# A decoder layer on one core: setup folded into the mixer's first steps, query pieces ahead of row norms, sums and last norm rearranged

## The chip, the cores and the metric

The kernel runs on one core of a Trainium2 chip. The metric is the device time of one execution in microseconds (us), a median over several runs. A lower number is better. All operands are fp32; products that need full precision are made of a high and a low part (fp32r), so most matrix products stand three times in the program: high by high, high by low, low by high.

## What is computed

A post-norm decoder layer over 64 sequences of 64 tokens of width 128 (4096 tokens, 32 tiles of 128 rows):

```python
# 1 mixer
u, z = split(x @ W_in.T); u = silu(conv3(u) + conv_b)
delta = softplus(u @ W_dt.T)
dA = exp(delta @ (-exp(A)).T); dBu = (delta @ B.T) * u
xs_t = dA_t * xs_(t-1) + dBu_t;  ds_t = ds_(t-1) + u_t * xs_t      # scans of 64
x = layernorm(x + ((xs @ C) * z * ds) @ W_out.T)
# 2 cross attention: 16 heads of 64, softmax over [ctx, x]
x = layernorm(x + attention(ctx, x, Wq, Wkv, Wout))
# 3 experts: top 4 of 32, each silu(x @ g) * (x @ u) @ d, and a shared expert of 512
x = layernorm(x + routed(x) + silu(x @ sg.T) * (x @ su.T) @ sd.T)
```

The attention never forms queries, keys and values of single heads: it uses the products Wq Wk^T and Wv Wout of each head (m_parts and n_parts, 16 heads of 128x128, in a high and a low part).

## The kernel before

The five engines (TensorE, ScalarE, VectorE, GpSimd, and SyncE, which issues the plain DMAs) each run one hand-written list of instructions, in order, and wait for each other on semaphores. Nothing is scheduled by a tool: a wait stops all that stands behind it on that engine.

**Setup** (`setup_phase`) is a block of its own. SyncE issues 16 weight loads and the first two loads of x (`xin`). ScalarE takes exp(A) and rounds W_in, A and B to their high parts (`_hi`), VectorE subtracts to get the low parts (`_lo`), TensorE makes eight sets of head products, of four 128x128 each, into PSUM (`setup_bank`), which ScalarE and VectorE turn into `m_parts` and `n_parts`, and then the shared expert's and the router's weights are split. No engine goes on before the block has ended.

**Mixer** (`mixer_phase`) works on eight blocks of 512 tokens: `step(k)` has a front for block k+1 (the projection `PU`, `PZ` and the convolution, Silu to `us`, `zs`, softplus, delta) and a back for block k (products with A into `PA` and B into `PB`, exp to `dA`, `dBu`, two scans `xs` and `acc`, the product with C, the gate `xcz`, output rows). `turned(k + 2)`, in the middle of step k, transposes block k+2 of `xin`, and so needs its load. Steps -1, 0 and 1 are written out, 2 to 5 are a loop, 6 and 7 are written out. SyncE's list is: the whole of x once more in rows (`xall`, 2 MB), the router bias, 16 small loads of gains and shifts, 24 stores of zeros over the rows that the experts will read (`xs_rows<-zero_rows`, 512 KB each), and only then the loads of `xin` for blocks 2 and on. The output rows, normed on ScalarE (`xall<-h,nb,rstd`), go back into `xall`.

**The bridge** is step 7 of the mixer and the first steps of attention. TensorE makes five query pieces `qT` (two PSUM banks, so that piece i needs piece i-2 evicted), ScalarE evicts them; ahead of that ScalarE has two sets of four row norms (`xall`, `kvn`), the first of which waits for `nb` of GpSimd. Then TensorE does the output rows and the first scores, VectorE their maximum (`nmx`, behind the last scan `acc`), ScalarE the exponential (`probs`).

**Experts**: GpSimd scatters tokens to `xs_rows` and, with `gather`, collects each token's four results from `y_rows` into `got`: 128 indirect DMAs, 4 for each tile, one behind the other on GpSimd. `got` holds 16 tiles, so a gather of tile i waits for the weighted sums of tile i-16.

**The shared loop** makes the shared expert for 8 groups q of four tiles: TensorE gate (`PA`) and up (`PZ`) for four chunks, and `down(q - 1)` (32 products into `PB`); ScalarE Silu (`sgs`); VectorE `hsT` for each chunk, which frees the bank that TensorE needs two chunks later, and `sh`. Between them VectorE has weighted sums (`sums(lo, n)`: 4n instructions `sh<-got,wts`) and moments (`c_st`, `c_mv`) of finished tiles. In the last part VectorE does sums, moments, reciprocal and the norm itself (`ob`) of the tiles in small sets, ScalarE only the square root (`c_sd`), SyncE the stores.

Of the kernel before, what the change touches and what calls it, by code (L numbers as in the profile page):

```python
# [96 lines left out]
def setup_phase(nc, t, w, x_steps):  # L97

    with ExitStack() as ctx:
        a = Alloc(nc, ctx)  # L100
        wqT = a.sb("wqT", [P, 8, P])
        wkvT = a.sb("wkvT", [P, 2, 8, P])
        wo = a.sb("xwout_raw", [P, 8, P])
        win, apr, bpr, sg, su = (a.sb(n, [P, HS]) for n in ("win_raw", "a_raw", "b_raw", "sgate_raw", "sup_raw"))
        rou = a.sb("router_raw", [P, E])
        a_exp = a.sb("a_exp", [P, HS])
        bank = [a.ps(f"setup_bank{i}") for i in range(8)]
        s_first, s_heads, s_rest, s_const, s_act, s_dve, s_exp, s_prod, s_hi = (
            a.sem("u_" + n) for n in ("first", "heads", "rest", "const", "act", "dve", "exp", "prod", "hi"))
        block = ctx.enter_context(nc.Block())  # L110
        flat = lambda ap: ap[:, :, :].rearrange("p a b -> p (a b)")
        first = [(win[:, :], w["W_in"]), (apr[:, :], w["A_proj"]), (bpr[:, :], w["B_proj"])]
        heads = [(flat(wqT), w["Wq"]), (wkvT[:, :, :, :].rearrange("p s c m -> p (s c m)"), w["Wkv"]),
                 (wo[:, :, :], w["Wout"].rearrange("(c p) d -> p c d", p=P))]
        rest = [(sg[:, :], w["sgate_w"]), (su[:, :], w["sup_w"]), (rou[:, :], w["router_w"]),
                (flat(t["wdtT"]), w["W_dt"]), (flat(t["woT"]), w["W_out"]), (flat(t["sdT"]), w["sdown_w"]),
                (t["cW"][:, :, :], w["C_proj"].rearrange("(c p) d -> p c d", p=P)),
                (t["conv_w"][:, :, :], w["conv_w"].rearrange("(c p) a k -> p c (a k)", p=P)),
                (t["conv_b"][:, 0:1], w["conv_b"][0:P].rearrange("(p o) -> p o", o=1)),
                (t["conv_b"][:, 1:2], w["conv_b"][P:DI].rearrange("(p o) -> p o", o=1))]  # L120
        early = [([d[:, :] for d in t["winT"]], win), ([flat(d) for d in t["aT"]], a_exp), ([flat(d) for d in t["bT"]], bpr)]
        late = [([d[:, :] for d in t["sgT"]], sg), ([d[:, :] for d in t["suT"]], su), ([t["rT"][:, i, 0:E] for i in range(2)], rou)]

        def both(ap, n):
            half, j = n % 4 // 2, n % 2
            return ap[:, 8 * half:8 * half + 8, :].rearrange("p (c j) m -> p c j m", j=2)[:, :, j, :]

        @block.sync
        def _(sp):
            for dst, src in first:  # L130
                sp.dma_start(dst, src).then_inc(s_first, 16)
            for dst, src in heads:
                sp.dma_start(dst, src).then_inc(s_heads, 16)
            for dst, src in rest:
                sp.dma_start(dst, src).then_inc(s_rest, 16)
            for j in range(2):
                sp.dma_start(t["xin"][j][:, :, :], x_steps[j]).then_inc(t["s_x"][j], 16)
            sp.wait_ge(s_rest, 16 * len(rest))

        @block.gpsimd  # L140
        def _(pl):
            pl.memset(t["ident"][:, :], 0.0).then_inc(s_const, 1)
            pl.memset(t["mhalf"][:, :], -0.5).then_inc(s_const, 1)
            pl.memset(t["eps"][:, :], EPS).then_inc(s_const, 1)
            pl.memset(t["one"][:, :], 1.0).then_inc(s_const, 1)
            pl.wait_ge(s_const, 4)
            pl.affine_select(out=t["ident"][:, :], in_=t["ident"][:, :], compare_op=ALU.not_equal, fill=1.0,
                             base=0, pattern=[[-1, P]], channel_multiplier=1).then_inc(s_const, 1)

        @block.tensor  # L150
        def _(pe):
            pe.wait_ge(s_heads, 16 * len(heads))
            for n in range(8):
                lhs, rhs = (wqT[:, :, :], wkvT[:, 0]) if n < 4 else (wkvT[:, 1], wo[:, :, :])
                half, j = n % 4 // 2, n % 2
                for i in range(4):
                    c = 4 * half + i
                    last = pe.matmul(bank[n][:, i * P:i * P + P], lhs[64 * j:64 * j + 64, c, :], rhs[64 * j:64 * j + 64, c, :],
                                     start=True, stop=True)
                last.then_inc(s_prod, 1)  # L160

        @block.scalar
        def _(act):
            act.wait_ge(s_first, 16 * len(first))
            act.activation(a_exp[:, :], apr[:, :], ACT.Exp).then_inc(s_exp, 1)
            act.activation(early[0][0][0], early[0][1][:, :], ACT.Copy).then_inc(s_act, 1)
            act.wait_ge(s_exp, 1)
            for dst, src in early[1:]:
                act.activation(dst[0], src[:, :], ACT.Copy).then_inc(s_act, 1)
            for n in range(8):  # L170
                act.wait_ge(s_prod, n + 1)
                act.activation(both(t["m_hi"] if n < 4 else t["n_hi"], n), bank[n][:, :].rearrange("p (c m) -> p c m", m=P), ACT.Copy,
                               scale=DH ** -0.5 if n < 4 else 1.0).then_inc(s_hi, 1)
            act.wait_ge(s_rest, 16 * len(rest))
            for dst, src in late:
                act.activation(dst[0], src[:, :], ACT.Copy).then_inc(s_act, 1)

        @block.vector
        def _(dve):
            def low(i, dst, src):  # L180
                dve.wait_ge(s_act, i + 1)
                dve.tensor_tensor(dst[1], src, dst[0].bitcast(F32), ALU.subtract).then_inc(s_dve, 1)
            for i, (dst, src) in enumerate(early):
                low(i, dst, src[:, :])
            for n in range(8):
                dve.wait_ge(s_prod, n + 1)
                dve.wait_ge(s_hi, n + 1)
                src = bank[n][:, :].rearrange("p (c m) -> p c m", m=P)
                if n < 4:
                    dve.scalar_tensor_tensor(out=both(t["m_lo"], n), in0=src, scalar=DH ** -0.5,  # L190
                                             in1=both(t["m_hi"], n).bitcast(F32), op0=ALU.mult, op1=ALU.subtract).then_inc(s_dve, 1)
                else:
                    dve.tensor_tensor(both(t["n_lo"], n), src, both(t["n_hi"], n).bitcast(F32), ALU.subtract).then_inc(s_dve, 1)
            for i, (dst, src) in enumerate(late):
                low(3 + i, dst, src[:, :])
# [1755 lines left out]
```

## Time and profile before

| | |
|---|---|
| median of 3 runs | 1028.63 us (1028.40 to 1028.79) |
| the profiled execution, its own time | 1029.24 us |
| its span (first to last instruction) | 1027.4 us |
| mean granted TensorE clock | 0.959 of full speed |
| busy: TensorE, VectorE, ScalarE, GpSimd | 895.9, 717.0, 620.9, 493.1 us |
| chain that ended last, by engine | TensorE 46%, GpSimd 14%, VectorE 12%, issue 11%, ScalarE 9%, SyncE's queue 4% |

The profile gives the time of every instruction of one execution, in us from the span's start, and for each stretch of idle time of an engine what released it. PE is TensorE, PEld its weight loads, DVE VectorE, ACT ScalarE, POOL GpSimd, SPq SyncE's queue; L268 is line 268 of the program. The chain that ended last is followed back from the end, at each step to what released it. PEclk is the granted clock of TensorE, 1.00 being 2.4 GHz and 0.50 being 1.2 GHz.

### The profile page before, as it was taken

Reading aid. Unit: us, or ns where it says so; the run is one execution under the profiler, and the core shown is the slowest. Engines: PE = TensorE matmul, PEld = TensorE weight load, DVE = VectorE, ACT = ScalarE, POOL = GpSimd, SP = SyncE. Lnnn points to the kernel's source line nnn. Section 1 sums busy time; section 2 is a strip of 40 time slices with the busy share of each in tenths; the row PEclk is TensorE's granted clock in tenths of the full one; section 3 lists DMA queues with packets and bytes.
Section 4 is the critical chain, followed back from the end, with each engine's and each line's share of the span. In section 5 each row is a group of like instructions: output and inputs, shape, how many; then the busy total and the mean of one; then the engine's idle time right before and its main releaser. Section 6 shows DMA issues by size and latency. Waiting matters only on the chain.

```text
span 1027.4 us, 19677 instructions
## 1 busy us (share of the span) xinstructions
PE 895.9 (87%) x5992; PEld 753.6 (73%) x5992; DVE 717.0 (70%) x1757; ACT 620.9 (60%) x1799; POOL 493.1 (48%) x573
## 2 busy tenths in 40 slices
PE   3729999789999999999999899999879979999970
PEld 3416666578888788887887778777669969987860
DVE  3328899946667777677777877767787536785568
ACT  3628888658777677776777667766435535543310
POOL 1000100536433444334443778776557757777772
PEclk9779999989999999999999999999999989999995
DMA  6790010000000000000000032000447757872222
GB/s 201 249 353 22 10 31 1 12 11 11 11 1 12 10 10 10 0 10 11 12 11 2 24 106 78 24 24 27 131 120 216 222 174 191 218 185 52 52 76 76
DMA packets 86918, 77.07 MB, mean 75 GB/s; under 512 B 8768, under 2 KB 76736, under 8 KB 85952
## 3 DMA queue, kind: packets, MB, share of 16 engines
q1 hardware_dynamic: 78656, 59.43, 19.3%
q0 software_dynamic: 8192, 16.79, 5.8%
q8 instruction: 34, 0.56, 0.2%
q14 instruction: 36, 0.29, 0.1%
HBM read 38.44 MB, written 35.65 MB: 72 GB/s over the span
## 4 chain that ended last, share of the span: by engine, by line
PE 46%; POOL 14%; DVE 12%; issue 11%; ACT 9%; SPq 4%; DMA 1%; DVEq 0%; ACTq 0%; POOLq 0%
POOL xs_rows L573 9%; PE PZ L1032 6%; PE PB L878 6%; PE PA L1024 6%; PE PU L996 5%; PE PB L1058 4%; SPq L268 3%; POOL pnorm L1393 3%; PE PB L1117 2%; PE PA L1137 2%; PE PZ L1137 2%; PE PZ L1109 2%; PE PU L1147 2%; PE PA L1109 2%; ACT probs L1236 2%
## 5 line engine op out<-in xcount | busy, mean ns | idle before, releaser
L1236 ACT ACTIVATE probs<-PA,nmx 128x128 f32<-128x128 f32 x512 | 181.6, 368 | 152.6 <-DVE nmx L1611 152.2
L1393 POOL TENSOR_TENSOR pnorm<-probs,rec 128x512 f32<-128x512 f32 x128 | 134.2, 1048 | 229.9 <-DVE rec L1654 229.5
L579 POOL DMA_INDIRECT got<-y_rows,rows x128 | 125.0, 977 | 45.5 <-issue 37.5
L573 POOL DMA_INDIRECT xs_rows<-xall,rows x128 | 126.5, 989 | 42.2 <-issue 33.7
L1032 PE MATMUL PZ<-pT,kvtok 128*128 128x512 f32 x256 | 133.0, 601 | 13.1 <-DVE pT L1639 13.0
L878 PE MATMUL PB<-lat_hi,m_parts 128*128 128x256 f32 x492 | 139.5, 346 | 4.6 <-DVE lat_lo L1599 4.3
L1024 PE MATMUL PA<-kvT,qT 128*128 128x128 f32 x1024 | 134.8, 275 | 0.0
L1639 DVE COPY pT<-PB 128x512 f32<-128x512 f32 x128 | 88.2, 689 | 58.5 <-PE PB L1058 57.6
L1024 PEld LDWEIGHTS PA<-kvT,qT 128*128 128x128 f32 x1024 | 125.3, 191 | 0.5 <-issue 0.5
L996 PE MATMUL PU<-oT_hi,n_parts 128*128 128x256 f32 x512 | 122.4, 302 | 1.1 <-DVE oT_lo L1617 1.0
L1611 DVE TENSOR_REDUCE nmx<-PA 128x4 f32<-128x512 f32 x128 | 87.6, 684 | 50.3 <-PE PA L1024 50.1
L878 PEld LDWEIGHTS PB<-lat_hi,m_parts 128*128 128x128 f32 x492 | 84.2, 188 | 31.8 <-issue 19.6
L1236 ACT ACTIVATION_READ_ACCUMULATOR probs<-PA,nmx 128x1 f32 x512 | 104.8, 205 | 0.0
L996 PEld LDWEIGHTS PU<-oT_hi,n_parts 128*128 128x128 f32 x512 | 87.6, 189 | 2.7 <-DVE oT_lo L1617 2.2
L1617 DVE TENSOR_TENSOR oT_lo<-PZ,oT_hi 128x512 fp32r<-128x512 f32 x127 | 86.5, 681 | 0.7 <-ACT oT_hi L1250 0.2
L1058 PE MATMUL PB<-ident,pnorm 128*128 128x128 f32 x512 | 77.7, 274 | 5.8 <-POOL pnorm L1393 5.7
L1250 ACT ACTIVATE oT_hi<-PZ 128x512 fp32r<-128x512 f32 x128 | 79.2, 619 | 4.9 <-PE PZ L1032 4.9
L1137 PE MATMUL PA<-x,w_now 128*128 128x128 f32 x384 | 75.7, 279 | 0.3 <-DVE w_now L1717 0.3
L1137 PE MATMUL PZ<-x,w_now 128*128 128x128 f32 x384 | 75.3, 278 | 0.0
L882 ACT ACTIVATE qT<-PB 128x512 f32<-128x512 f32 x123 | 75.1, 611 | 0.0
L996 PE MATMUL PU<-oT_lo,n_parts 128*128 128x256 f32 x256 | 71.9, 281 | 0.0
L878 PE MATMUL PB<-lat_lo,m_parts 128*128 128x256 f32 x246 | 69.0, 280 | 0.0
(250 smaller groups left out, 2006.5 us busy)
## 6 DMA issues: line engine op xcount, KB each, us to landing
xs_rows<-zero_rows SPq DMA_DIRECT2D x24, 512.0 KB, 5.6
xj<-xs_rows SPq DMA_DIRECT2D x48, 256.0 KB
y_rows<-yj SPq DMA_DIRECT2D x48, 256.0 KB, 2.4
xin<-in_x_dram SPq DMA_DIRECT2D x8, 256.0 KB, 4.2
raw<-in_ctx_dram SPq DMA_DIRECT2D x32, 64.0 KB, 2.3
raw<-xall SPq DMA_DIRECT2D x32, 64.0 KB, 2.1
xs_rows<-xall,rows POOLq DMA_INDIRECT x128
w<-in_L_ffn_gate_w_dram SPq DMA_DIRECT2D x2, 1024.0 KB, 6.4
```

The costliest lines, as they stand in the source:

```text
L573: pl.indirect_dma_start(xs_rows[g][:, :], bass.IndirectOffsetOnAxis(ap=rows[:, k, i:i + 1], axis=0), xall[:, i, :], None).then_inc(s_sc[g] ...
L579: pl.indirect_dma_start(got[:, i % GT * TOPK + k, :], None, y_rows[:, :], bass.IndirectOffsetOnAxis(ap=rows[:, k, i:i + 1], axis=0)).then_ ...
L878: last = pe.matmul(dst[:, j * AT:j * AT + AT], l, r, start=(m == 0), stop=(m == 2))
L996: last = pe.matmul(psN[:, 0:AT], l, r, start=(hd + j == 0 and m == 0), stop=(hd + j == HEADS - 1 and m == 2))
L1024: last = pe.matmul(psS[u % 2][:, c * P:c * P + P], qT[g][:, b, 2 * c:2 * c + 2, :].rearrange("p h q -> p (h q)"), kvT[p2][:, b * P:b * P + ...
L1032: pe.matmul(psO[u % 2][:, :], kvtok[p2][:, u % AB, :], pt[u % 2][:, :], start=True, stop=True).then_inc(s_O, 1)
L1058: last = pe.transpose(psT[:, c * P:c * P + P], pn[u % 2][:, c, :], t["ident"][:, :])
L1137: last = pe.matmul(dst[j % 2][:, i * P:i * P + P], ws[j * G4 + i][:, lo:lo + P], x4[j % 2][:, i * P:i * P + P], start=True, stop=True)
L1236: act.activation(pr[u % 2][:, c, :], psS[u % 2][:, c * P:c * P + P], ACT.Exp, bias=nmx[u % 2][:, c:c + 1], accum_out=sm[u % 2][:, c:c + 1] ...
L1393: pl.tensor_tensor(pn[u % 2][:, :, :], pr[u % 2][:, :, :], rec[u % 2][:, :].rearrange("p (c o) -> p c o", o=1).broadcast_to([P, 4, P]), AL ...
L1611: dve.tensor_reduce(nmx[u % 2][:, :], psS[u % 2][:, :].rearrange("p (c m) -> p c m", m=P), AX.X, ALU.max, negate=True).then_inc(s_mx, 1)
L1639: dve.tensor_copy(pt[u % 2][:, :], psT[:, :]).then_inc(s_ptc, 1)
```

## The change

There are four parts.

1. `setup_phase` is gone. Its work stands in the lists of the mixer: SyncE's loads are in a new order, with the loads of block 0 and of W_in first, and go straight on into `xall`; the splits of W_in, A and B are in step -1, the head products 0 to 3 at the end of step -1 on TensorE (`head_product`) and in step 0 on ScalarE and VectorE (`head_high`, `head_low`), the head products 4 and 5 at the end of step 0 and in step 1, 6 and 7 within step 1, the last splits at the end of step 1. Head products use the mixer's own banks `PZ` and `PB`.
2. In step 7 ScalarE evicts the five query pieces ahead of the row norms.
3. Sums of ten tiles (16 to 25) stand in the shared loop, two tiles each behind q = 3, 4, 5, ahead of `shared` in q = 6, and behind q = 7; before, those of four tiles (16 to 19) stood behind q = 6 and 7. Gathers are waited for in smaller lots.
4. The last norm is on ScalarE: VectorE makes `c_nb` = -mean x reciprocal, and ScalarE writes `ob` = scale x `sh` + bias. The sets are 16, 10, 2, 3 and 1 tiles.

```diff
 def mixer_phase(nc, ctx, t, w, x, xall, xs_rows, bank):
+    temp = Fixed(nc, ctx, EARLY_AT)
+    first_loads = [(win[:, :], w["W_in"]), (t["conv_w"][:, :, :], w["conv_w"].rearrange("(c p) a k -> p c (a k)", p=P)),
...
+    def head_product(pe, n):
+        if n == 0:
+            pe.wait_ge(s_heads, 16 * len(head_loads))
+            pe.wait_ge(s_zs, 1)
+        if n == 4:
+            pe.wait_ge(s_dBu, 1)
+        if n >= 4:
+            pe.wait_ge(s_low, 3 + n - 1)
...
+    def head_high(act, n):
+        act.wait_ge(s_prod, n + 1)
...
+    def head_low(dve, n):
+        dve.wait_ge(s_prod, n + 1)
+        dve.wait_ge(s_hi, n + 1)
...
     def sync(sp, lead):
+        sp.dma_start(xin[0][:, :, :], x_steps[0]).then_inc(s_x[0], 16)
+        for dst, src in first_loads:
+            sp.dma_start(dst, src).then_inc(s_first, 16)
+        for dst, src in second_loads:
+            sp.dma_start(dst, src).then_inc(s_second, 16)
+        sp.dma_start(xin[1][:, :, :], x_steps[1]).then_inc(s_x[1], 16)
+        for dst, src in head_loads:
+            sp.dma_start(dst, src).then_inc(s_heads, 16)
+        for dst, src in rest_loads:
+            sp.dma_start(dst, src).then_inc(s_rest, 16)
         sp.dma_start(xall[:, :, :], x.rearrange("(t p) d -> p t d", p=P)).then_inc(s_xall, 16)
...
+            if early and k == 1:
+                head_product(pe, 6)
+                head_product(pe, 7)
             if back:
...
+            if early and k == 0:
+                head_product(pe, 4)
+                head_product(pe, 5)
...
+            if not front:
+                for i in range(lead["pieces"]):
+                    lead["query_turned"](act, i)
             if late:
                 normal_rows(act, k)
             if not turn:
                 lead["rows"](act, k - (MS - 2))
-            if not front:
-                for i in range(lead["pieces"]):
-                    lead["query_turned"](act, i)
...
-LOTS = [(16, 4), (20, 4), (24, 4), (28, 3), (31, 1)]
+LOTS = [(16, 2), (18, 2), (20, 2), (22, 2), (24, 4), (28, 3), (31, 1)]
+ENDS = [(0, 16), (16, 10), (26, 2), (28, 3), (31, 1)]
...
+        def norms(number, lo, n):
+            act.wait_ge(s_cnb, number + 1)
+            for i in range(lo, lo + n):
+                act.activation(ob[:, i, :], sh[:, i, :], ACT.Identity, bias=c_nb[:, i:i + 1], scale=c_rs[:, i:i + 1]).then_inc(s_ob, 1)
+        for number, (lo, n) in enumerate(ENDS):
             root(lo, n)
+            norms(number, lo, n)
...
+            if q == 6:
+                sums(22, 2)
             if q > SH0:
                 shared(q - 1)
             if q in (4, 5):
                 moments(8 * (q - 4), 8)
-            if q >= 6:
-                sums(*SETS[GT // 4 + q - 6])
+            if q == 3:
+                dve.wait_ge(s_w, 6)
+            if 3 <= q <= 5:
+                sums(10 + 2 * q, 2)
+            if q == 7:
+                sums(24, 2)
...
+        for number, (lo, n) in enumerate(ENDS):
+            if lo > GT:
                 sums(lo, n)
+            if number:
+                scales(number - 1, *ENDS[number - 1])
+                moments(lo, n)
+        scales(len(ENDS) - 1, *ENDS[-1])
```

SyncE's list where the block of setup ended (`xin` is x of blocks 0 and 1, `xall` all rows of x). Before:

```order
L135 DMA cW<-in_L_attn_C_proj_dram 128x2x256
L135 DMA conv_w_sb<-in_L_attn_conv_w_dram 128x2x3
L135 DMA conv_b_sb<-in_L_attn_conv_b_dram 128x1 x2
L137 DMA xin<-in_x_dram 128x4x128 x2
L99 UNCONDITIONAL_BRANCH
L1882 UNCONDITIONAL_BRANCH
L262 DMA xall<-in_x_dram 128x32x128
L264 DMA rbias<-in_L_ffn_router_bias_dram 128x32
```

Of the change, the same place:

```order
L234 DMA sgate_raw<-in_L_ffn_sgate_w_dram 128x512
L234 DMA sup_raw<-in_L_ffn_sup_w_dram 128x512
L234 DMA router_raw<-in_L_ffn_router_w_dram 128x32
L234 DMA sdT<-in_L_ffn_sdown_w_dram 128x512
L235 DMA xall<-in_x_dram 128x32x128
L237 DMA rbias<-in_L_ffn_router_bias_dram 128x32
```

The two branches, where the queue waited for the end of the block, are gone; the loads ahead of `xall` are the same ones in another order.

TensorE's list of the change at the end of step 0 and the start of step 1 (L329 transposes `xin`, L277 is the product with C, L142 a head product, L339 the projection, L369 the product with A):

```order
L329 MATMUL PU<-ident,xin 128x128 x4
L277 MATMUL PZ<-xs,cW 128x512 x4
L142 MATMUL PB<-xwout_raw,wkvT 128x128 x8
L339 MATMUL PU<-xT_hi,winT_hi 128x512
L339 MATMUL PU<-xT_lo,winT_hi 128x512
L339 MATMUL PU<-xT_hi,winT_lo 128x512
L339 MATMUL PU<-xT_hi,winT_hi 128x512
L339 MATMUL PU<-xT_lo,winT_hi 128x512
L339 MATMUL PU<-xT_hi,winT_lo 128x512
L142 MATMUL PB<-xwout_raw,wkvT 128x128 x8
L369 MATMUL PA<-delta_hi,aT_hi 128x512
```

Before, the same rows stand there without the two of L142, which were in the block of setup.

VectorE's list in the shared loop of the change, from the eviction of group 3 to that of group 4 (L1747 and L1753 write `sh`, L1740 is `hsT`). Before, the two rows of L1753 are not there:

```order
L1747 TENSOR_TENSOR sh<-PB,sh 128x512
L1840 BN_STATS c_st<-sh 128x6 x8
L1845 BN_AGGR c_mv<-c_st 128x2 x8
L1753 SCALAR_TENSOR_TENSOR sh<-got,wts,xall 128x128 x2
L1753 SCALAR_TENSOR_TENSOR sh<-got,wts,sh 128x128 x6
L1740 TENSOR_TENSOR hsT_64<-sgs_107,PZ 128x512
L1740 TENSOR_TENSOR hsT_64<-sgs_108,PZ 128x512
L1733 TENSOR_TENSOR sx_lo_104<-PB,sx_hi_102 128x512
L1740 TENSOR_TENSOR hsT_64<-sgs_107,PZ 128x512
L1740 TENSOR_TENSOR hsT_64<-sgs_108,PZ 128x512
L1747 TENSOR_TENSOR sh<-PB,sh 128x512
```

The two rows stand ahead of the `hsT` of the next group, and so are what TensorE's third chunk waits behind.

## Rows read from the trace of the kernel before

**Rows 1.** The chain that ended last, 69 to 82 us: start us, duration us, what.
```profile
69.24 6.12 DMA xin<-in_x_dram
76.52 4.84 PE PZ L301 x8
```

**Rows 2.** SyncE's queue, 10 to 70 us: start, duration, line, what it issues.
```profile
10.77 1.82 SPq L137 DMA_DIRECT2D xin<-in_x_dram  x2
22.58 0.90 SPq L262 DMA_DIRECT2D xall<-in_x_dram  x1
23.52 5.54 SPq L264 DMA_DIRECT2D rbias<-n_L_ffn_router_bias_dram  x1
...
40.17 28.67 SPq L268 DMA_DIRECT2D xs_rows<-zero_rows  x24
```

**Rows 3.** TensorE, ScalarE, VectorE, 75 to 84 us; last, in brackets, idle before and its releaser.
```profile
75.41 1.11 PE L353 MATMUL PU<-ident,xin 128*128 128x128 f32 x4 [17.99 <-DMA xin<-in_x_dram]
81.23 1.23 ACT L470 ACTIVATE delta_hi<-delta 128x512 fp32r<-128x512 f32 x2 [0.76 <-DVE delta L499]
82.65 0.50 PE L382 MATMUL PA<-delta_hi,aT_hi 128*128 128x512 f32 x1
83.11 1.22 DVE L346 TENSOR_TENSOR xcz<-PZ,zs 128x1024 f32<-128x1024 f32 x1
```

**Rows 4.** Stretches: us, then PE, PEld, DVE, ACT, POOL busy, PEclk, DMA share, GB/s.
```profile
60.00:75.00 15.00, 0.00 (x0) 0.00 (x0) 1.22 (x1) 0.00 (x0) 0.00 (x0) 0.57 1.01 369
935.00:939.00 4.00, 3.70 (x11) 2.96 (x12) 2.13 (x4) 1.20 (x2) 3.08 (x4) 0.62 0.20 48
952.00:962.00 10.00, 10.00 (x65) 8.86 (x64) 4.13 (x6) 3.00 (x5) 7.56 (x8) 1.00 0.22 54
```

**Rows 5.** ScalarE and VectorE in the block of setup.
```profile
15.69 0.60 ACT L172 ACTIVATE m_parts<-setup_bank 128x512 fp32r<-128x512 f32 x1 [0.42 <-PE setup_bank L158]
15.37 0.69 DVE L190 SCALAR_TENSOR_TENSOR m_parts<-setup_bank,m_parts 128x512 fp32r<-128x512 f32 x1 [0.32 <-ACT m_parts L172]
```

**Rows 6.** The bridge, 201 to 215 us, four engines.
```profile
201.38 2.22 POOL L317 TENSOR_TENSOR nb<-mn,rstd 128x4 f32<-128x4 f32 x1
203.64 1.65 ACT L308 ACTIVATE xall<-h,nb,rstd 128x128 f32<-128x128 f32 x4 [5.54 <-POOL nb L317]
207.37 0.58 PE L878 MATMUL PA<-lat_hi,m_parts 128*128 128x256 f32 x1 [5.52 <-ACT qT L882]
204.91 2.29 DVE L546 TENSOR_TENSOR_SCAN acc<-keep,gx 128x1024 f32<-128x1024 f32 x1
214.78 0.69 DVE L1611 TENSOR_REDUCE nmx<-PA 128x4 f32<-128x512 f32 x1 [7.59 <-PE PA L1024]
```

**Rows 7.** GpSimd's gathers, 933 us to the last.
```profile
933.16 2.31 POOL L579 DMA_INDIRECT got<-y_rows,rows  x1 [0.30 <-issue]
1008.24 0.95 POOL L579 DMA_INDIRECT got<-y_rows,rows  x1 [0.31 <-issue]
```

**Rows 8.** TensorE and VectorE in the shared loop, 935 to 966 us.
```profile
935.30 0.50 PE L1109 MATMUL PZ<-sx_hi,suT_hi 128*128 128x512 f32 x1 [2.39 <-DVE hsT L1680]
964.89 1.25 DVE L1680 TENSOR_TENSOR hsT<-sgs,PZ 128x512 f32<-128x512 f32 x2
965.79 0.40 PE L1109 MATMUL PZ<-sx_hi,suT_hi 128*128 128x512 f32 x1
```

**Rows 9.** VectorE and ScalarE from 981 us to the end.
```profile
981.88 2.19 DVE L1693 SCALAR_TENSOR_TENSOR sh<-got,wts,sh 128x128 f32<-128x128 f32 x8
995.38 0.69 DVE L1687 TENSOR_TENSOR sh<-PB,xall 128x512 f32<-128x512 f32 x1 [1.90 <-PE PB L1117]
996.27 4.19 DVE L1788 TENSOR_SCALAR ob<-sh,c_mv,c_rs 128x128 f32<-128x128 f32 x16
1021.08 0.30 ACT L1345 ACTIVATE c_sd<-c_mv,eps 128x3 f32<-128x3 f32 x1 [4.60 <-DVE c_mv L1785]
1024.77 0.35 DVE L1788 TENSOR_SCALAR ob<-sh,c_mv,c_rs 128x128 f32<-128x128 f32 x1
```

More of the change, by code:

```diff
@@ L94, in sb @@
         return self.at(name, shape, place, dt)
[L97 to L195, printed above, removed]
@@ new lines, in four_heads, with head_bank @@
+    def four_heads(ap, n):
+        half, j = n % 4 // 2, n % 2
+        return ap[:, 8 * half:8 * half + 8, :].rearrange("p (c j) m -> p c j m", j=2)[:, :, j, :]
+    def head_bank(n):
+        return (PZ if n < 2 else PB)[:, n % 2 * MT:n % 2 * MT + MT]
+    def head_product(pe, n):
[6 more added lines that the diff above has]
+            pe.wait_ge(s_low, 3 + n - 1)
+        lhs, rhs = (wqT[:, :, :], wkvT[:, 0]) if n < 4 else (wkvT[:, 1], wo[:, :, :])
+        half, j = n % 4 // 2, n % 2
+        for i in range(4):
+            c = 4 * half + i
+            last = pe.matmul(head_bank(n)[:, i * P:i * P + P], lhs[64 * j:64 * j + 64, c, :], rhs[64 * j:64 * j + 64, c, :],
+                             start=True, stop=True)
+        last.then_inc(s_prod, 1)
@@ L406, in step @@
                 turned(k + 2, par)
+            if early and k == -1:
+                for n in range(4):
+                    head_product(pe, n)
             if back and front:
+                if early and k == 0:
+                    pe.wait_ge(s_rest, 16 * len(rest_loads))
                 state_rows(pe, k, front)
@@ L429, in step @@
                                    bias=t["conv_b"][:, c:c + 1], scale=t["conv_w"][:, c, 1:2]).then_inc(s_tap, 1)
+            if early and k == 0:
+                for n in range(4):
+                    head_high(act, n)
+            if early and k == 1:
+                head_high(act, 6)
+                head_high(act, 7)
             if not front:
@@ L517, in step @@
                                              in1=d[:, :, 0:SEQ - 1], op0=ALU.mult, op1=ALU.add).then_inc(s_cr, 1)
+            if early and k == -1:
+                split_low(dve, 1)
+                split_low(dve, 2)
+            if early and k == 0:
+                for n in range(4):
+                    head_low(dve, n)
+            if early and k == 1:
+                head_low(dve, 6)
+                head_low(dve, 7)
             if not turn:
@@ L562, in step @@
                 gate_rows(dve, k, par)
+            if early and k == 1:
+                for i in range(3, 6):
+                    split_low(dve, i)
         steady(dve, step)
-    sems = dict(dBu=s_dBu, xcz=s_xcz, h=s_h, x1=s_x1, zr=s_zr, gain=s_gain, op=s_op, gains=16 * len(loads), y=s_y, acc=s_acc)
+    sems = dict(const=s_const, dBu=s_dBu, xcz=s_xcz, h=s_h, x1=s_x1, zr=s_zr, gain=s_gain, op=s_op, gains=16 * len(loads), y=s_y, acc=s_acc)
     rest = dict(output_rows=output_rows, state_rows=state_rows, normal_rows=normal_rows, row_scales=row_scales, row_stats=row_stats,
```

131 lines of the change are left out of this document (99 added, 32 removed).

## The prediction

> **What bounds the kernel now.** I read the chain of work that ended last first, then each engine's timeline around the places that the change touches, then the stretches. The whole is not bound by one engine: it is a row of stages that hand over to each other, so a gain in one stage is passed on whole, if the stage's last wait really ends sooner. Three places matter.
>
> *Start.* The chain runs through SyncE's stores of zeros, then the load of block 2, which lands 6.12 us after its issue at 69.24 [rows 1]. TensorE has by then stood idle for 17.99 us [rows 3]. So up to 75.4 us no engine's arithmetic decides, but SyncE's list: `xall` at 22.58, 5.54 us of waiting at `rbias` behind it, 16 small loads, and 24 stores in 28.67 us from 40.17 on [rows 2]. In the stretch from 60 to 75 us DMA is busy all the time (share 1.01, 369 GB/s) and TensorE does nothing [rows 4]: the stores run at the speed of the DMA engines, and nothing in the change touches that. What the block of setup costs is therefore only the time for which it holds SyncE's list: its last issue ends at 10.77 + 1.82 = 12.59, and `xall` goes out at 22.58.
>
> *Bridge.* VectorE stands idle for 7.59 us until 214.78, because TensorE waited 5.52 us for a query piece's bank, because ScalarE had waited 5.54 us for `nb` of GpSimd and did eight row norms before it evicted [rows 6].
>
> *End.* VectorE is the last engine: after the eviction of the last group (995.38) it norms 16 tiles in 4.19 us, and goes on without a gap with sums, moments and norms until 1024.77 + 0.35 = 1025.12 [rows 9]. The gathers end sooner, at 1008.24 + 0.95 = 1009.2 [rows 7].
>
> **Start, worked out.** The loads ahead of `xall` are the same; without the block `xall` can be issued at about 12.6, 10.0 us sooner. That is the upper bound. But it then queues behind loads that have not landed: these 17 are 4.9 MB, at the 369 GB/s of [rows 4] 13.3 us, and with about 2.5 us of start they are done at about 16. `rbias` got free 29.06 - 22.58 = 6.5 us after the issue of `xall`; 16 + 6.5 = 22.5 is the late bound (6.6 us sooner than 29.06). Some of the 6.5 is the start of a transfer, which overlaps, so I take the middle: 8.3 us. The load of block 2 lands at about 67.1. Is TensorE there? Its steps -1 and 0 start about 15 us sooner, and the moved work up to there (six sets of head products at most 1.02 us each by ScalarE's rhythm of 0.60 and 0.42 idle, [rows 5]) is far less than this and the 18 us of idle time. So splits of A and B, head products 0 to 3 and their evictions cost nothing; without the idle time they would be some 6 us.
>
> Behind the load the cover is gone, and here the change adds work. Before, the product with A starts 82.65 - 75.41 = 7.24 us after the transposes [rows 3]. Now TensorE does head products 4 and 5 (about 1.1 us) after the product with C (4.84, at the lower clock level, [rows 1]), and 6 and 7 wait for `head_low` 4 and 5, which stand on VectorE behind `xcz`. That ends at 84.33 - 75.41 = 8.9; two lows at 0.6 to 0.69 [rows 5] end at 9.6 and 10.2, and product 7 at 10.8. The product with A stands behind it: **3.5 us** later, and `dA`, on ScalarE, and the rest of the step with it. ScalarE's four evictions of 0.60 lie in these waits (its `delta_hi` ends at 82.46, 7.05 after the transposes, [rows 3]). The last splits (three on each engine, at most 1.4 us) I take at 0.3, since ScalarE and VectorE each have short waits in the next step. Net: 8.3 - 3.5 - 0.3 = **4.5 us**; bounds 6.6 - 3.5 - 1.4 = 1.7 and 10.0 - 3.5 = 6.5.
>
> **Bridge.** ScalarE evicts as soon as the pieces come (the first at about 201.1), 0.6 to 0.8 us each, all five by about 204.9; TensorE makes the other three at once, at the full clock. Then four `xall` (1.65) and four `kvn` (as long): until about 208.1. TensorE's output rows and first scores are done by 207.1. VectorE's `acc` ends at 204.91 + 2.29 = 207.20 [rows 6], so `nmx` runs at 207.3 instead of 214.78, and the first exponential starts at 208.1, behind `kvn`, instead of 215.47. **7.4 us**. What is late next is `acc` and `kvn`, together. The row norms end 1.2 us later than now; the load of the next rows waits for them and has 20 us. If GpSimd's gain on the second `kvn` delays something, 5.5.
>
> **Loop.** Behind group 3 and behind group 4 VectorE now does moments and two tiles' sums, 2.19 us for eight instructions [rows 9], ahead of the next `hsT`. That was at 964.89 and TensorE's third chunk, which waits for it, at 965.79 [rows 8]. Now the first `hsT` ends at 964.89 + 2.19 + 0.69 = 967.8: TensorE waits about 1.9 us, twice: 3.8. Sums behind q = 3 have the length that moments have later without a wait, behind q = 6 they lie in the wait for `down`, behind q = 7 they replace others: nothing. A wait has a second price: after 2.39 us of idle time at 935.30 [rows 8] the granted clock of the next 4 us was 0.62, between the levels of 2.4 and 1.2 GHz, where it is 1.00 otherwise [rows 4], which cost 0.38 x 4 = 1.5 us. For gaps of 1.9 us I count it once of two. The loop ends 5.3 us later, with the last group evicted at 1001.4.
>
> **End.** A norm on ScalarE costs what `xall<-h,nb,rstd` does, 1.65 / 4 = 0.41 us [rows 6], against 0.26 on VectorE: 16 are 6.6 us. Then each set waits for the one ahead on ScalarE, since the square root stands behind its norms: root 0.30 [rows 9], reciprocal and `c_nb` about 0.4. Chain from 1001.4: 0.5 + 6.6, then 0.7 + 4.1, 0.7 + 0.9, 0.7 + 1.3, 0.7 + 0.4 = 16.6, and 1.0 where VectorE is still at sums: 1019.1 against 1025.1. **6.0 us**. So ScalarE is the new bound of the end. VectorE alone would be done sooner.
>
> The gathers: GpSimd's gather took 2.31 us instead of 0.95 while VectorE did 16 sums [rows 7], 1.36 us more. Two more sets of sums than before fall into the time of the gathers, so the last ends at about 1010.6, and its tile's data some 2 us later; the chain above needs it at 1013. Beside it: the Trainium skill, SBUF — State Buffer, Who interferes with whom, says that a VectorE instruction with two SBUF inputs and a GpSimd instruction that reads SBUF shut each other out. By that rule the two sets could hold the gathers for all their 4.4 us.
>
> **Sum.** 4.5 + 7.4 + 6.0 = 17.9. Span 1027.4 - 17.9 = 1009.5; the profiled execution had 1029.24, 1.84 more, and stood 0.6 above the median: **1010.7 us**, 17.9 below 1028.63.
>
> **Rivals.**
> - *No lateness in the loop* (0.13): if VectorE's sums run behind others without TensorE waiting, the end gains 5.3 more until the last tile's gather binds: 1010.6 + 2, four sums 1.5, last set 2.5 makes 1016.6, 8.5 instead of 6.0. 1008.2. Against it: [rows 8] leave 0.2 us of slack for 2.19.
> - *The queue does not move* (0.10): `xall` and `rbias` take what the block took before, and the front loses its 3.8: 1028.6 - 13.4 + 3.8 = 1019.0; half of it 1015.
> - *Gathers held* (0.08): GpSimd is locked out for the whole of the two sets, and for the sums of 28 to 30 too (3.2): last gather at 1009.2 + 7.6, end 6.5 later, 1023.3: 1014.9.
> - *Bridge not reached* (0.04): the first scores wait for something else than the pieces; gain 1 instead of 7.4: 1017.
> - *Slower* (0.03): TensorE's clock stays at the lower level from the first wait in the loop. A group of 9.6 us, nearly all products [rows 4], would take about 17 us. Three groups cost 22 us more, five 37: 1028.6 - 17.9 + 37 = 1048. It decides from 2.4 groups on. Against it: after 935 the clock was back within 7 us.
>
> **Chances.** Forecast 0.62. The range holds the bounds: all good, 6.5 + 7.4 + 8.5 = 22.4 gives 1006.2, a little less if the end's last sets are shorter; all bad, 1.7 + 5.5 + 3.5 = 10.7 gives 1017.9. I take 1003 to 1018. What can be told from no change here is about 0.2%, 2 us: faster 0.94, the same 0.02, slower 0.04.
>
> **What would show it.** `xall` issued at 12 to 13 and block 2 landed at 65 to 69; the product with A 10 to 11 us after those transposes; from there to step 7 the same intervals. First `nmx` 7 us sooner relative to the last `acc`'s start, with no wait on TensorE for `qT`. In the shared loop two waits of 1.5 to 2 us of TensorE for `hsT`, in the groups after 3 and 4. At the end ScalarE without gaps longer than 1 us between `ob`, last gather within 2 us of its old place relative to the first. It is wrong if the load of block 2 is not the last to come, if the head products cost more than 5 us, or if the gathers end last.

## The result, and the profile after

The changed kernel takes 1019.23 us (median of 4 runs, 1016.51 to 1020.50), against 1028.71 (1028.40 to 1029.42) for the kernel before: ratio 0.990, 95% interval 0.988 to 0.992. It is faster by 9.5 us where 17.9 were forecast, and lies above the range of 1003 to 1018. Its runs spread over 4.0 us. The profiled execution is the fastest of the four (1016.51, span 1014.7), so even there 5.8 us of the forecast are missing, and another 2.7 between it and the median.

First the places that the forecast named. SyncE's queue after (start, duration, line, what it issues) answers to [rows 2]:

```profile
13.09 0.89 SPq L235 DMA_DIRECT2D xall<-in_x_dram  x1
31.95 28.63 SPq L241 DMA_DIRECT2D xs_rows<-zero_rows  x24
```

TensorE in steps 0 and 1 (L329 transposes, L142 head products 6 and 7, L369 the product with A) answers to [rows 3]:

```profile
66.70 1.12 PE L329 MATMUL PU<-ident,xin 128*128 128x128 f32 x4 [29.19 <-DMA xin<-in_x_dram]
76.26 1.75 PE L142 MATMUL PB<-xwout_raw,wkvT 64*128 64x128 f32 x16 [0.22 <-DVE n_parts L159]
77.95 0.50 PE L369 MATMUL PA<-delta_hi,aT_hi 128*128 128x512 f32 x1
88.37 0.60 PE L329 MATMUL PU<-ident,xin 128*128 128x128 f32 x4
```

Block 2 is transposed at 66.70 instead of 75.41, 8.7 us sooner (8.3 forecast). The product with A comes 11.25 us after it instead of 7.24: 4.0 us (3.5 forecast). Block 3 is transposed at 88.37; before, that was at 93.06. So 4.7 us were in hand at this place, and the term of the start was right up to here. But VectorE's last scan in step 7, and the maximum of the first scores behind it, stand so:

```profile
205.77 2.29 DVE L594 TENSOR_TENSOR_SCAN acc<-keep,gx 128x1024 f32<-128x1024 f32 x1
208.09 0.69 DVE L1671 TENSOR_REDUCE nmx<-PA 128x4 f32<-128x512 f32 x1
```

Against [rows 6] the scan is 0.86 us *later* (204.91 before). The bridge did its part: from that scan's start to `nmx` it is 2.32 us instead of 9.87, 7.55 us (7.4 forecast). The 4.7 us of the start were lost between 93 and 205 us, in steps 2 to 7, whose lists the change leaves as they were but for the bridge. Four engines, in step 2 and from step 6 to 7 (a row's last bracket is the engine's idle time before it):

```profile
97.33 0.68 DVE L166 TENSOR_TENSOR sgT_lo<-sgate_raw,sgT_hi 128x512 fp32r<-128x512 f32 x1
103.28 0.37 DVE L303 BATCH_NORM_AGGREGATE mv<-st 128x2 f32<-128x6 f32 x4
104.94 2.29 DVE L585 TENSOR_TENSOR_SCAN xs<-dA,dBu 128x1024 f32<-128x1024 f32 x1
105.29 1.93 POOL L293 TENSOR_TENSOR nb<-mn,rstd 128x4 f32<-128x4 f32 x1
107.38 1.65 ACT L284 ACTIVATE xall<-h,nb,rstd 128x128 f32 x4 [2.15 <-POOL nb L293]
...
181.38 2.29 DVE L585 TENSOR_TENSOR_SCAN xs<-dA,dBu 128x1024 f32<-128x1024 f32 x1
181.56 2.10 POOL L293 TENSOR_TENSOR nb<-mn,rstd 128x4 f32<-128x4 f32 x1
183.70 1.65 ACT L284 ACTIVATE xall<-h,nb,rstd 128x128 f32<-128x128 f32 x4 [2.03 <-POOL nb L293]
...
193.47 0.64 PE L369 MATMUL PA<-delta_hi,aT_hi 128*128 128x512 f32 x1 [2.92 <-DVE delta_lo L538]
```

And the stretch of step 7 (columns as in [rows 4]):

```profile
192.00:196.00 4.00, 2.53 (x6) 2.00 (x7) 3.90 (x8) 3.27 (x5) 0.00 (x0) 0.71 0.08 20
```

The kernel before in step 2, and below that in step 6, for comparison:

```profile
106.67 0.37 DVE L327 BATCH_NORM_AGGREGATE mv<-st 128x2 f32<-128x6 f32 x4
108.30 1.23 DVE L532 TENSOR_TENSOR dBu<-PB,us 128x1024 f32<-128x1024 f32 x1 [1.26 <-PE PB L362]
108.69 0.20 POOL L317 TENSOR_TENSOR nb<-mn,rstd 128x4 f32<-128x4 f32 x1
109.61 2.29 DVE L537 TENSOR_TENSOR_SCAN xs<-dA,dBu 128x1024 f32<-128x1024 f32 x1
```

```profile
183.98 0.20 POOL L317 TENSOR_TENSOR nb<-mn,rstd 128x4 f32<-128x4 f32 x1
184.17 2.29 DVE L537 TENSOR_TENSOR_SCAN xs<-dA,dBu 128x1024 f32<-128x1024 f32 x1 [0.47 <-DVE dBu L532]
```

`nb` is four numbers a row and takes GpSimd 0.20 us. Where it starts after VectorE's scan `xs` has started, it does not end before the scan does: 105.29 + 1.93 = 107.22, and the scan ends at 104.94 + 2.29 = 107.23; again 181.56 + 2.10 = 183.66, and 181.38 + 2.29 = 183.67. ScalarE's row norms stand behind `nb`, and wait 2.15 and 2.03 us. Before, `nb` of step 2 began 0.92 us ahead of the scan, because VectorE had to wait 1.26 us for TensorE ahead of `dBu`. Now that wait is gone, since VectorE comes late itself: it works without a gap from `dBu` of step 1 on, and the splits at 97.33 take 1.31 us of it, just what the wait was. They push the moments (`mv`) and so `nb`, while `dBu` and the scan follow at once: `mv` stands 1.66 us ahead of the scan instead of 2.94.

In step 6 the order was close before as well: `nb` began 0.19 us ahead of the scan, and VectorE had stood idle for 0.47 us. In the changed kernel that idle time is gone and `nb` begins 0.18 us behind the scan. Why the 0.47 us are gone the rows do not show. In step 7 TensorE then stands idle for 2.92 us, and its granted clock is 0.71 over the stretch shown, where before it was idle for 1.23 us and the clock stayed at 1.00.

From the scan `xs` of step 2 to that of step 3 it is 20.81 us instead of 18.55, from that of step 6 to that of step 7 20.80 instead of 17.15. These are 2.3 and 3.65 us; 0.4 come back in step 5, and so 4.7 us in hand became 0.86 of loss.

The rest of the trace, TensorE and VectorE in the shared loop, then the last gather and the last norm, which answers to [rows 7 to 9]:

```profile
962.01 0.50 PE L1164 MATMUL PZ<-sx_hi,suT_hi 128*128 128x512 f32 x1 [1.75 <-DVE hsT L1740]
973.63 0.51 PE L1164 MATMUL PZ<-sx_hi,suT_hi 128*128 128x512 f32 x1 [1.75 <-DVE hsT L1740]
993.46 0.69 DVE L1747 TENSOR_TENSOR sh<-PB,xall 128x512 f32<-128x512 f32 x1 [1.70 <-PE PB L1172]
1001.94 0.95 POOL L630 DMA_INDIRECT got<-y_rows,rows  x1 [0.30 <-issue]
1010.59 0.49 ACT L1405 ACTIVATE ob<-sh,c_nb,c_rs 128x128 f32<-128x128 f32 x1 [0.42 <-DVE c_nb L1893]
```

Two waits of 1.75 us for `hsT`. The periods of these groups are 11.62 and 11.63 us instead of 9.61: 4.0 us (3.8 forecast), and here the granted clock stays at 1.00 behind both. The last eviction ends at 994.15 and the last norm at 1011.08, 16.9 us (17.7 forecast). Counted from the first gather (845.41 before, 838.80 after), the last norm ends 7.4 us sooner; 1.3 of these go again where the last store takes 3.6 us to the end of the span instead of 2.3. That is 6.1 where the forecast had 6.0.

### The profile page after: what moved, and what is told of

Its sections match the earlier page's. It is cut to its first block, busy times and chain, and to the rows that moved or that the text cites. A ratio compares the mean times of both kernels' runs of the same rounds, so it can differ in the third digit from the quotient of the medians.

```text
span 1014.7 us, 19668 instructions
## 1 busy us (share of the span) xinstructions
PE 894.3 (88%) x5990; PEld 751.6 (74%) x5992; DVE 706.5 (70%) x1726; ACT 631.5 (62%) x1827; POOL 493.1 (49%) x573
## 4 chain that ended last, share of the span: by engine, by line
PE 46%; issue 20%; POOL 13%; DVE 11%; ACT 9%; DMA 1%; DVEq 0%; ACTq 0%; POOLq 0%
POOL xs_rows L624 7%; PE PZ L1087 6%; PE PB L933 6%; PE PA L1079 6%; PE PU L1051 5%; PE PB L1113 4%; POOL pnorm L1453 3%; PE PA L1192 3%; PE PZ L1192 3%; PE PB L1172 3%; PE PU L1202 2%; PE PZ L1164 2%; ACT probs L1291 2%; PE PA L1164 2%; DVE nmx L1671 1%
## 5 line engine op out<-in xcount | busy, mean ns | idle before, releaser
L1291 ACT ACTIVATE probs<-PA,nmx 128x128 f32<-128x128 f32 x512 | 181.6, 368 | 149.6 <-DVE nmx L1671 149.1
```

The lines of the kernel that those rows point to most:

```text
L1291: act.activation(pr[u % 2][:, c, :], psS[u % 2][:, c * P:c * P + P], ACT.Exp, bias=nmx[u % 2][:, c:c + 1], accum_out=sm[u % 2][:, c:c + 1] ...
```

## The experiments

**Theories.** *Lock*: GpSimd's `nb` and VectorE's scan, which reads two operands from SBUF, shut each other out; the loss of the mixer is `nb` held in steps 2 and 6 and the falls of TensorE's clock behind it. *Work*: head products and splits simply cost more than was counted. *End*: the loss and the spread lie in the loop and behind it. Each run was timed beside runs of the kernel before, whose median was 1029.5 to 1029.6 us in all three sets (9 to 17 runs, spread over 2 to 4 us); the ratios are to these.

**The changed kernel again.** No edit.

> The changed kernel once more, unchanged, for a second trace and for its spread (1016.5 to 1020.5 in four runs, where the kernel before spread 1.0 us). Theory A (lock): GpSimd's nb (0.20 us long when free) falls behind the start of VectorE's scan xs and is held until it ends, about 2 us, in some of the mixer's steps, by chance of some tenths of a us; the second trace then differs from the first in which steps have a nb of 1.9 to 2.1 us, and its total by about 2 us for each. Theory B (work): the head products and splits themselves cost more than counted; then both traces show the same steps and the same total within 0.5 us. Theory C (end): the spread lies behind 900 us.

1017.77 us (1016.63 to 1019.84, 5 runs), ratio 0.989 (0.987 to 0.991). In this trace `nb` is held in the same two steps (1.92 and 2.10 us), so the chance is not in which `nb` is held. It is in what follows. TensorE in step 2, and its stretches:

```profile
116.91 0.79 PE L339 MATMUL PU<-xT_hi,winT_hi 128*128 128x512 f32 x1 [3.03 <-DVE h L316]
```

```profile
116.00:120.00 4.00, 3.09 (x7) 2.48 (x8) 3.83 (x6) 2.18 (x4) 0.00 (x0) 0.54 0.00 0
120.00:124.00 4.00, 4.00 (x12) 3.10 (x11) 3.75 (x12) 1.16 (x2) 0.14 (x1) 0.61 0.00 0
```

Both traces have an idle time of 3.0 us at this place (before: 0.77). In the first the clock stayed at 1.00; here it is 0.54 and 0.61 of full speed over 8 us, near the lower level of 1.2 GHz, and from the scan of step 2 to that of step 3 it is 2.85 us more (the scan `acc` of step 7 at 209.00 instead of 205.77; this run took 1018.87). So between these two traces the difference is the clock's, and the held `nb` gives it the occasion. In step 7 the clock fell in both. The shared loop has the same chance: behind the second wait for `hsT` the clock falls here, and that group takes 13.20 us instead of 11.63.

```profile
975.53 0.50 PE L1164 MATMUL PZ<-sx_hi,suT_hi 128*128 128x512 f32 x1 [1.75 <-DVE hsT L1740]
975.00:979.00 4.00, 3.47 (x11) 2.77 (x12) 2.29 (x4) 1.20 (x2) 3.09 (x4) 0.68 0.21 56
```

Over its nine runs the median of the changed kernel is 1018.0.

**The scan waits for nb.**

```diff
                 at_least(dve, s_gx, k)
+                if late:
+                    dve.wait_ge(s_rstd, 2 * (k - 1))
                 dve.tensor_tensor_scan(xs[:, :], dA[:, :], dBu[:, :], 0.0, ALU.mult, ALU.add).then_inc(s_xs, 1)
```

> The changed kernel, and VectorE's scan xs waits in the steps that norm rows until GpSimd has written nb, so that nb can't fall into the scan. Theory A: every nb is 0.20 to 0.5 us long, ScalarE's 2.15 us in step 2 and 2.03 us in step 6 are gone, and so is the fall of TensorE's clock in step 7 (1.6 us): 1016.5 of the profiled run becomes about 1011, the median of 1019.2 about 1011 to 1012, with a spread under 1 us. Theory B: no gain, 0.3 to 0.5 us a step lost by the later scan, 1019 to 1021.

1012.38 us (1011.97 to 1013.33), ratio 0.984 (0.982 to 0.985). A wait *added* to the changed kernel makes it 5.4 us faster and its spread 1.4 us. GpSimd in steps 2 and 6, and step 7's stretch:

```profile
105.55 0.20 POOL L293 TENSOR_TENSOR nb<-mn,rstd 128x4 f32<-128x4 f32 x1
180.08 0.20 POOL L293 TENSOR_TENSOR nb<-mn,rstd 128x4 f32<-128x4 f32 x1
```

```profile
192.00:196.00 4.00, 3.86 (x17) 2.82 (x15) 3.93 (x19) 1.01 (x1) 1.88 (x5) 1.00 0.02 4
```

All `nb` take 0.20 us, the clock is 1.00, the last scan starts at 201.38, 3.5 us ahead of [rows 6], and `nmx` at 203.70. This bears out the theory of the lock, and speaks against that of work: no work was taken away. What is left to the forecast of 1010.7 is 1.7 us.

**Setup work in the idle time.** Head products 4 to 7 and the last splits, with their parts on ScalarE and VectorE, before the transposes of block 2:

```diff
+            if early and k == 0:
+                for n in range(4, 8):
+                    head_product(pe, n)
             if turn:
                 turned(k + 2, par)
```

> The changed kernel with head products 4 to 7 and the last three splits done in step 0 before the transposes of block 2, where all engines wait for its load for 27 us. If the work behind the load costs 4.0 us (product with A 11.25 instead of 7.24 us after the transposes) and the splits push VectorE's moments late: the transposes of block 3 come 4.0 us sooner after those of block 2, and nb of step 2 is short again: 4.0 + 2.2 = 6.2 us less, 1013, by theory A, where step 6 remains a chance of 2 us and more on either side. Theory B: the same 4 us and no more for nb, 1015.

1010.46 us (1009.92 to 1011.67), ratio 0.982 (0.981 to 0.984). Block 3 is transposed 18.38 us after block 2, as before the change (17.65) and unlike after it (21.67). GpSimd in steps 2 and 6:

```profile
101.03 0.20 POOL L293 TENSOR_TENSOR nb<-mn,rstd 128x4 f32<-128x4 f32 x1
176.30 2.10 POOL L293 TENSOR_TENSOR nb<-mn,rstd 128x4 f32<-128x4 f32 x1
```

`nb` of step 2 is free again. That of step 6 is not, so the splits in step 1 are not what holds it. The time is below what either theory gave (1013 and 1015). The gain, 7.3 us against the other run of the changed kernel, is 3.3 of placement and 2.2 of `nb`; the rest, 1.8, fits the fall of the clock in step 2, which has no occasion any more (TensorE waits 0.76 us there). The run moves head products and splits together, and no run moves the splits alone.

**Sums ahead of the eviction.**

```diff
+            if 3 <= q <= 6:
+                sums(10 + 2 * q, 2)
             if q > SH0:
                 shared(q - 1)
             if q in (4, 5):
                 moments(8 * (q - 4), 8)
-            if 3 <= q <= 5:
-                sums(10 + 2 * q, 2)
```

> The changed kernel with the sums of tiles 16 to 21 ahead of the eviction of the shared group (shared) instead of behind it, where VectorE waits 2.81 us for the down product. The two waits of TensorE for hsT (2.0 us each) should be gone: the last group's eviction 4.0 us sooner after the first gather, and the end 4.0 us sooner as long as the last gather (1001.94, landing about 1005) does not bind; ScalarE's chain of norms then ends about 1007. Expected 1015.2. If the waits of TensorE come from the moments alone, nothing changes.

1019.25 us (1017.48 to 1020.22), ratio 0.990 (0.989 to 0.992): nothing. Yet both waits for `hsT` are gone, and from the first gather to the last eviction it is 149.1 us instead of 154.7. What it gained VectorE waits for at the end:

```profile
1002.16 3.24 DVE L1753 SCALAR_TENSOR_TENSOR sh<-got,wts,sh 128x128 f32<-128x128 f32 x12 [3.61 <-DMA got<-y_rows,rows]
```

The row waits 3.61 us for the data of a gather, and another 1.13 stand ahead of the last tile's sums. The gathers take 163.6 us from first to last here, 163.1 in the changed kernel and 162.8 before: they are one chain, and the last norm ends 7.5 us behind its last issue here and 9.1 in the changed kernel. Counted from the first gather, the last norm ends at 171.1 us here, and at 172.3 and 173.2 in the two traces of the changed kernel; and the last store ends the span 5.5 us after it, where it was 3.6 and 2.6. To the end of the span it is 175.2 to 176.6 us in all eight traces that end with parts 3 and 4 as the change has them, whether the last eviction begins 149.1 or 155.7 us after the first gather. So the lateness in the loop, which the forecast priced at 5.3 us and placed rightly, cost almost nothing, since the gathers would have taken its place. The theory of the end falls with it.

**One part alone.** The kernel before with the bridge's swap, part 2 of the diff ahead of the prediction:

> The kernel before with one edit: in step 7 ScalarE evicts the query pieces ahead of the row norms. The prediction's term is 7.4 us (7.55 measured between the last scan acc and nmx in the changed kernel): 1029 becomes 1021.5. If the bridge's gain needs the rest of the change, or is given back before the experts, less than 5.

1021.63 us (1021.35 to 1022.84), ratio 0.992 (0.991 to 0.994): 8.0 us.

```profile
200.43 2.22 POOL L317 TENSOR_TENSOR nb<-mn,rstd 128x4 f32<-128x4 f32 x1
203.95 2.29 DVE L546 TENSOR_TENSOR_SCAN acc<-keep,gx 128x1024 f32<-128x1024 f32 x1
206.30 0.69 DVE L1611 TENSOR_REDUCE nmx<-PA 128x4 f32<-128x512 f32 x1
```

`nb` is held here too (2.22 us), but it no longer stands ahead of the query pieces, and nobody waits for it.

Part 1 alone, the kernel before without the block of setup, bridge and end as they were:

> The kernel before with part 1 alone (no block of setup), bridge and end as before. The prediction's term was 4.5 us: 1024.5. Theory A (lock): the gain of 4.7 us at block 3 is eaten by held nb in steps 2 and 6 and a fall of the clock in step 7; with nb of step 7 short (0.20 instead of 2.22 us) the old bridge starts 2 us sooner: 1026 to 1029, with a spread of 2 to 4 us between executions where the kernel before has 1 to 2.

1026.82 us (1024.09 to 1029.92, 12 runs), ratio 0.997 (0.996 to 0.999): 2.8 us.

```profile
106.13 1.92 POOL L293 TENSOR_TENSOR nb<-mn,rstd 128x4 f32<-128x4 f32 x1
183.74 2.10 POOL L293 TENSOR_TENSOR nb<-mn,rstd 128x4 f32<-128x4 f32 x1
203.03 0.20 POOL L293 TENSOR_TENSOR nb<-mn,rstd 128x4 f32<-128x4 f32 x1
208.93 2.29 DVE L594 TENSOR_TENSOR_SCAN acc<-keep,gx 128x1024 f32<-128x1024 f32 x1
212.42 0.69 DVE L1662 TENSOR_REDUCE nmx<-PA 128x4 f32<-128x512 f32 x1 [1.20 <-PE PA L1075]
```

The last scan is 4.0 us later than in [rows 6], and `nmx` still 2.4 sooner. In step 7 `nb` is not held any more (0.20 us against 2.22 in [rows 6]), TensorE waits 2.65 us for the bank instead of 5.52, and its clock is 1.00 from 208 to 212 us, where it was 0.50: the old bridge is quicker by these. So this part alone has no gain at the last scan; what it gains is the bridge's, and it goes once the bridge is swapped.

Parts 3 and 4 alone, the kernel before with the loop's sums and the last norm on ScalarE:

> The kernel before with parts 3 and 4 alone. The prediction's term is 6.0 us, 6.0 was measured between the first gather and the end: 1023. The run with the sums ahead showed that the end can't be sooner than about 7.5 us after the issue of the last gather, which is 163 us after the first; here that is 1008.3 + 7.5, and 1.5 us more as in the changed kernel: 1019.5 for span and 1021.5 for time if that bound alone decides; 1023 by the sum.

1023.60 us (1023.29 to 1024.07), ratio 0.994 (0.993 to 0.995): 6.0 us, the forecast's term. Bridge and end alone multiply to 0.986, which is 1015.5 us, and the whole change takes 1018 to 1019: with the bridge swapped, the setup costs 2 to 4 us, where 4.5 were to be gained.

**Zeros behind the loads.**

```diff
+        for j in range(2):
+            sp.wait_ge(s_xTp, j + 1)
+            sp.dma_start(xin[j][:, :, :], x_steps[2 + j]).then_inc(s_x[j], 16)
         sp.wait_ge(s_const, 6)
         for g in range(2):
...
-        with sp.Fori(1, MS // 2) as i:
+        with sp.Fori(2, MS // 2) as i:
```

> The changed kernel with the loads of xin for blocks 2 and 3 ahead of the 24 stores of zeros on SyncE's list. By the prediction's reading the start is bound by this list alone: block 2 can land at about 36 instead of 66.7 us, and TensorE ends step 0 at 37.5, so that 27 to 29 us are gained: 1019 becomes 990 to 992. If the stores must be done ahead of something in the mixer, or the loads of later blocks wait for them, half of that. The held nb of steps 2 and 6 may fall out either way, 2 us each.

989.80 us (987.82 to 990.27), ratio 0.961 (0.959 to 0.962). TensorE transposes block 2 without a wait, and SyncE's stores run beside the mixer:

```profile
38.25 0.60 PE L332 MATMUL PU<-ident,xin 128*128 128x128 f32 x4
```

```profile
31.70 1.14 SPq L240 DMA_DIRECT2D xin<-in_x_dram  x2
32.88 29.60 SPq L244 DMA_DIRECT2D xs_rows<-zero_rows  x24
```

28.45 us sooner than 66.70, nearly all of it kept. The reading of the start was right: SyncE's list alone bound it, and the stores of zeros (29.6 us) had no reason to be ahead of those loads.

**The scan waits, in the kernel before.** The same edit as above.

> The kernel before, with VectorE's scan xs made to wait for nb as in the run on the changed kernel. In the trace of before only nb of step 7 was held (2.22 us). Theory A (lock): it becomes 0.20 us, ScalarE's row norms in step 7 start 1.9 us sooner, and so does everything to nmx: 1029.6 becomes 1027.5 to 1028. If held nbs are an effect and not a cause, no gain, or 0.3 us lost for each late scan.

1026.24 us (1025.22 to 1027.81), ratio 0.997 (0.996 to 0.998): 3.3 us, 1 to 2 more than expected. Three engines at the bridge, against [rows 6]:

```profile
201.32 0.20 POOL L317 TENSOR_TENSOR nb<-mn,rstd 128x4 f32<-128x4 f32 x1
201.56 1.65 ACT L308 ACTIVATE xall<-h,nb,rstd 128x128 f32<-128x128 f32 x4 [3.51 <-POOL nb L317]
211.75 0.69 DVE L1613 TENSOR_REDUCE nmx<-PA 128x4 f32<-128x512 f32 x1 [3.26 <-PE PA L1026]
```

`nb` is written at 201.52 instead of 203.60, and `nmx` comes 3.0 us sooner: 2.1 are the wait, the rest fits the clock, since TensorE stands idle for 3.48 us instead of 5.52 and is granted 0.98 from 208 to 212 us instead of 0.50. The lock was there before the change, in the group of rows that the prediction itself rests on.

**Both remedies.** The two diffs together, the work in the idle time and the scan's wait.

> The setup work of steps 0 and 1 in the idle time of step 0, and the scan's wait for nb. If the two remedies are about different losses they add up: the run with the work in the idle time still had nb of step 6 held 2.10 us and the clock's fall of step 7 (1.5 to 2 us); so 1010.5 becomes 1006.5 to 1007.5. If they mend the same loss, 1010.

1008.23 us (1007.87 to 1009.71), ratio 0.980 (0.978 to 0.981), 2.2 us less than the first alone and 1 us short of what was expected. At the last scan they do add up (196.89 instead of 200.50), and at the first gather still 3.2 of the 3.6 us are there; then the last eviction comes 155.7 us behind the first gather instead of 153.0, of which 1.6 are a fall of the clock behind the second wait for `hsT` (granted 0.64 over the next 4 us). It is 2.5 us under the forecast of 1010.7.

**The fastest version.** Zeros later, the scan's wait, sums ahead, and the square roots of two sets inside the norms ahead of them:

```diff
             for i in range(lo, lo + n):
+                if number < 2 and i == lo + 3 * n // 4:
+                    root(*ENDS[number + 1])
```

> The stores of zeros behind the loads of blocks 2 and 3, the scan's wait for nb, the sums ahead of the shared eviction, and ScalarE's square roots of sets 2 and 3 within the norms of the set ahead. From 989.8: nb 2.0 + 2.0 us and the clock's falls 1.5 to 3 us make 984; the end is bound by the last gather, landing about 2.7 us after its last issue, with 4 sums, moments, root, scale and norm behind it (about 4 us): 1 to 2 us less. 982 to 984.

983.91 us (981.55 to 986.55), ratio 0.956 (0.954 to 0.958), 45.6 us below the kernel before and 34 below the 1018.0 of the change. VectorE waits 3.78 us for a gather's data in its end, so the gathers bind it. No run takes the four edits apart.

On top of it the setup work ahead of the transposes of block 2, with the diff of the third run:

> The same, and head products 4 to 7 and the last splits before the transposes of block 2, as in the run with the setup in the idle time. There is no idle time there now, since the load of block 2 lands in time: the work that cost nothing there stands open here. It cost 4.0 us behind the load, and its chain (product, high part, low part, four times) is about as long ahead of it: 982 to 986, no difference that can be told from the run above. If half of it still hides behind VectorE's scans of step 0, 2 us less.

989.91 us (988.36 to 991.36), ratio 0.961 (0.960 to 0.963): 6.0 us slower, where no difference was expected. TensorE at head product 4, and the next stretch:

```profile
43.48 3.06 PE L142 MATMUL PB<-xwout_raw,wkvT 64*128 64x128 f32 x16 [5.14 <-DVE rT L166]
```

```profile
46.00:52.00 6.00, 5.54 (x25) 4.50 (x25) 2.95 (x5) 2.77 (x6) 0.00 (x0) 0.50 1.02 418
```

The product waits for all low parts that stand ahead of it on VectorE, and these now include the last splits, which stand behind two scans: 5.14 us of idle time, then 6 us at 0.50, which is 1.2 GHz. Block 2 is transposed at 50.03 instead of 37.06. The place that cost nothing inside an idle time of 29 us costs 6.0 us once that is gone.

## Why the prediction was wrong

- *Start, up to block 3*: right. Queue, landing, and head products behind the load came as worked out (8.7, 4.0, net 4.7 us). The loads ahead of `xall` are 18 and not 17; their 4.9 MB are right.
- *The step that failed*: "The last splits (three on each engine, at most 1.4 us) I take at 0.3, since ScalarE and VectorE each have short waits in the next step", and with it "from there to step 7 the same intervals". The splits fill VectorE's short wait, and this wait was what let `nb` go ahead of the scan in step 2. The price of 1.31 us on VectorE was 2.15 us on ScalarE, and in four of the five traces in which TensorE then stood idle for 3.0 us its clock fell, for 2.85 us more in the second trace of the changed kernel. The larger part is in step 6, 3.65 us with the fall in step 7, and it is not the splits': with them out of step 1 `nb` of step 6 was held all the same. It comes with part 1 (held in the run with part 1 alone, free in the runs with the bridge or the end alone); by what in it stays open. With both, the term of 4.5 us became -0.9 in the fastest execution and -4.1 and -3.3 in two others (last scan at 205.77, 209.00, and 208.24 with the sums ahead, 204.91 before). From 4.5 these are 5.4 to 8.6 us, the miss of 5.8 in the profiled run and 8.5 in the median.
- *The rivals* had no such case. One priced GpSimd's lock, but only for the gathers at the end, where [rows 7] showed 1.36 us; `nb` of 2.22 us beside a scan at [rows 6] is the same thing, and was read as the duration of `nb`. The Trainium skill, SBUF — State Buffer, Who interferes with whom, says that a VectorE instruction with two SBUF inputs contends with a GpSimd instruction that reads SBUF, calls the port pair that they share an exclusive lock, and has the order of issue decide who blocks. This case's traces agree: where `nb` begins behind the scan it ends with the scan, within 0.02 us.
- *Bridge*: right in place and size in the changed kernel (7.55 for 7.4). That about 3 us of the kernel before's 7.6 were the held `nb` and the clock behind it came out only with the scan's wait.
- *Loop and end*: the sum of 6.0 was right (6.1 in the trace, 6.0 alone). The loop's later end was real (4.7 us for 5.3: 4.0 in two groups, 0.9 already there when its sums began, 0.25 back in the last). Its wait of 1.9 us should read 2.0 by its own rows, 967.8 less 965.79, which is what two groups show. The fall of the clock, priced once of two, is a matter of chance: it came behind the second wait in three of the seven traces that have these waits, 1.6 us each time, and not in the first trace of the change. But the late end was no loss: the rival that took it away and gave 8.5 us instead of 6.0 gave no more than the forecast, by the run with the sums ahead.
- *Gathers*: the last came 163.14 us after the first, 0.3 more than before, not 1.4 more.
- The chances of the sign were right, the range was too narrow: it was made of bounds of the named terms, and held nothing for the 110 us between block 3 and the bridge.

What stays open: why the clock falls after one idle time of 3.0 us and not after another, and what in part 1 turns the order of `nb` and the scan in step 6. No run here told that apart.

## What to carry to other kernels

Before an edit in front of a long steady stretch is priced by its own work, list there the pairs of GpSimd and VectorE that may meet, with the distance of their starts: here 0.92 us of distance in one step and 0.19 in another were worth 2 us each. A short instruction (`nb`, 0.20 us) whose longest record ends with the scan beside it was not slow here, it was held, and a wait that ordered the two was faster than none. And the load that a whole start waits for should be looked for in the queue first: moving 24 stores behind it gave 28 us, where the whole change gave 10 to 12.
